# Attention's first unit starts after the first half's maxima, and the query parts are stored from GpSimd's queue

### What is the reference?

```python
def _L1_attn_ref(x, WQ, WK, WV, WO):
    Q = jnp.einsum('bsd,hkd->bhsk', x, WQ)
    K = jnp.einsum('bsd,hkd->bhsk', x, WK)
    V = jnp.einsum('bsd,hkd->bhsk', x, WV)
    scores = jnp.einsum('bhqd,bhkd->bhqk', Q, K) / math.sqrt(d_k)
    causal = jnp.tril(jnp.ones((seq_len, seq_len), dtype=bool))
    scores = jnp.where(causal, scores, -jnp.inf)
    probs = jax.nn.softmax(scores, axis=-1)
    attn = jnp.einsum('bhqk,bhkv->bhqv', probs, V)
    return jnp.einsum('bhsv,hdv->bsd', attn, WO)
...
x = x + _L1_attn_ref(_layernorm(x, axis=-1), ...)
```

### What does the change do?

Ahead of unit 0 stand only the six jobs of its first half and their rows. Unit 0's first four steps hold the fourteen jobs and the rows of its second half, and its other eight steps all maxima of unit 1; every later unit gives all maxima of the next unit. The query stores (24, of 256 KB each) go from SyncE's queue to GpSimd's, ahead of its row loads, with semaphores of their own.

```diff
-    STORES = 16 * (len(Q_ROWS) + len(K_ROWS))
+    STORES = 16 * len(K_ROWS)
...
-            if i:
+            if i > CPB:
                 out.insert(2, ("rows", (i - 1) // CPB, (i - 1) % CPB))
-            return out + ([("rows", u, half)] if i == GROUPS_OF_MAXIMA - 1 else [])
+            return out + ([("rows", u, half)] if i < CPB or i == GROUPS_OF_MAXIMA - 1 else [])
...
-            jobs = (maxima(2) if u == 0 else []) + maxima(2 * u + 3) + maxima(2 * u + 4)
+            early = maxima(1) if u == 0 else []
+            jobs = early + maxima(2 * u + 2) + maxima(2 * u + 3)
...
                     share = (sum(length[:t]) + length[t] * (point + 1) / POINTS) / sum(length)
+                    if early:
+                        first, part = sum(length[:HALF]) / sum(length), sum(cost[:len(early)]) / sum(cost)
+                        share = share / first * part if share <= first else part + (share - first) / (1 - first) * (1 - part)
...
-                    while given < len(jobs) and (sum(cost[:given]) < share * sum(cost) or (t, point) == (NST - 1, POINTS - 1)):
+                    while given < len(jobs) and (sum(cost[:given]) < share * sum(cost) - 1 or (t, point) == (NST - 1, POINTS - 1)
+                                                 or (given < len(early) and (t, point) == (HALF - 1, POINTS - 1))):
...
-        before = maxima(0) + maxima(1)
+        before = maxima(0)
...
                     for x in range(len(K_ROWS)):
                         sp.dma_start(scratch["kx"][b, :, x], parts[:, 1, K_ROWS[x], tok]).then_inc(s_store[b], 16)
-                        sp.dma_start(scratch["qx"][b, :, x], parts[:, 0, Q_ROWS[x], tok]).then_inc(s_store[b], 16)
...
                     if n == 0:
                         sp.wait_ge(s_store[b], STORES)
+                        sp.wait_ge(s_qstore[b], STORES)
...
             @block.gpsimd
             def _(pool):
+                for b in range(BATCH):
+                    pool.wait_ge(s_cut, 2 * CPB * (b + 1))
+                    for x in range(len(Q_ROWS)):
+                        pool.dma_start(scratch["qx"][b, :, x], parts[:, 0, Q_ROWS[x], b * SEQ:(b + 1) * SEQ]).then_inc(s_qstore[b], 16)
                 for k, job in enumerate(all_jobs):
```

### What did one profiled run look like?

One profiled execution on the slowest core, in us unless ns is written; L12 is line 12 of the kernel. 1 busy time (PEld: TensorE's weight loads), 2 busy tenths in 40 slices (PEclk: granted clock), 3 DMA queues, 4 the chain that ended last, 5 costly groups with the idle time before them and its releaser, 6 DMA issues. The chain is left out here.

```text
span 1982.2 us, 26694 instructions
## 1 busy us (share of the span) xinstructions
PE 1591.4 (80%) x9835; PEld 918.4 (46%) x9835; DVE 1380.9 (70%) x1721; ACT 1229.0 (62%) x2290; POOL 535.8 (27%) x368
## 2 busy tenths in 40 slices
PE   5655889898976239799768888888887669999997
PEld 2222444444434114597333333333332348888886
DVE  4885898989864663475687777877772348676765
ACT  5764897979844002253535677776776428878885
POOL 0222887878761017576000000000000000000000
PEclk8886999999996559899868999999998869999999
DMA  2113555454515101364290101111000023111101
GB/s 101 68 68 135 212 170 209 173 209 174 207 65 187 39 27 54 92 170 135 57 287 18 34 18 35 22 30 34 18 19 2 1 98 122 49 54 43 53 11 43
DMA packets 94370, 175.64 MB, mean 89 GB/s; under 512 B 15258, under 2 KB 51354, under 8 KB 92570
## 3 DMA queue, kind: packets, MB, share of 16 engines
q1 hardware_dynamic: 87586, 163.95, 25.8%
q0 software_dynamic: 6656, 10.00, 1.5%
HBM read 130.52 MB, written 42.89 MB: 87 GB/s over the span
## 5 line engine op out<-in xcount | busy, mean ns | idle before, releaser
L1720 ACT ACTIVATE attn_prob<-attn_p_s 128x512 f32<-128x512 f32 (+3 forms) x768 | 334.1, 489 | 180.6 <-PE attn_p_s L1588 105.2
L1784 DVE TENSOR_REDUCE attn_mx<-attn_p_m 128x2 f32<-128x1024 f32 (+2 forms) x320 | 345.7, 1114 | 81.1 <-PE attn_p_m L1616 41.2
L668 POOL TENSOR_TENSOR scan_hc<-scan_h,scan_c_bc 128x1024 f32<-128x1024 f32 x128 | 299.2, 2361 | 92.5 <-DVE scan_h L641 92.1
L641 DVE TENSOR_TENSOR_SCAN scan_h<-scan_decay,scan_p_b 128x1024 f32<-128x1024 f32 x128 | 284.3, 2269 | 3.7 <-POOL scan_hc L668 3.7
L547 PE MATMUL scan_p_y<-scan_hc,main_ident 128*128 128x512 f32 x512 | 252.2, 616 | 40.5 <-POOL scan_hc L668 29.9
L2123 DVE TENSOR_TENSOR experts_gl<-experts_g,experts_gh 128x1024 fp32r<-128x1024 f32 x128 | 156.6, 1223 | 102.7 <-ACT experts_gh L2101 102.6
L587 ACT ACTIVATE scan_dub_t<-scan_du_t,scan_b_t 128x128 f32<-128x128 f32 x640 | 195.2, 389 | 40.4 <-PE scan_p_b L514 40.3
L2097 ACT ACTIVATE experts_g<-experts_p_h,later_b 128x1024 f32<-128x1024 f32 x128 | 143.2, 1118 | 70.8 <-PE experts_p_h L2069 70.8
L1809 POOL DMA_DIRECT2D attn_qs<-attn_mt x64 | 35.8, 564 | 537.7 <-DVE attn_mt L1771 537.7
L1635 PE MATMUL attn_p_s<-attn_qs,attn_ks 51*128 51x512 bf16 (+3 forms) x768 | 132.2, 341 | 60.9 <-ACT attn_prob L1720 59.6
L1652 PE MATMUL attn_p_o<-attn_prob,attn_vp 128*9 128x512 f32 (+3 forms) x1536 | 165.0, 504 | 0.0
(11 more groups left out here) (294 smaller groups left out, 2967.4 us busy)
## 6 DMA issues: line engine op xcount, KB each, us to landing
scan_c_bc<-bc_scratch SPq DMA_DIRECT2D x128, 512.0 KB, 3.8
experts_share<-wt_scratch SPq DMA_DIRECT2D x32, 512.0 KB, 3.8
kx_scratch<-attn_parts SPq DMA_DIRECT2D x24, 256.0 KB, 6.0
qx_scratch<-attn_parts SPq DMA_DIRECT2D x24, 256.0 KB, 5.8
attn_ks<-kx_scratch SPq DMA_DIRECT2D x32, 192.0 KB, 4.1
attn_qs<-qx_scratch SPq DMA_DIRECT2D x64, 96.0 KB, 4.2
slots_scratch<-router_fill SPq DMA_DIRECT2D x4, 1320.0 KB, 9.0
experts_xr<-slots_scratch SPq DMA_DIRECT2D x16, 330.0 KB, 3.4
```

What stands on the lines that cost most here:

```text
L641: dve.tensor_tensor_scan(h[:, n % SLOTS], decay[:, n % DECAYS], p_b[:, slot], 0.0, ALU.mult, ALU.add).then_inc(s_scan, 1)
L668: pool.tensor_tensor(hc[:, n % SLOTS], h[:, n % SLOTS], c_bc[:, n % CRING], ALU.mult).then_inc(s_hc, 1)
L1720: act.activation(prob[:, n % RING, h, 0:CH - q0], p_s[:, e % 3, 0:CH - q0], ACT.Exp, scale=SCALE).then_inc(s_exp, 1)
L1784: dve.tensor_reduce(mx[:, c, :, pairs[0]:pairs[0] + n, qt:qt + 1], p_m[:, x, :, 0:n * wd].rearrange("p g (h w) -> p g h w", h=n), AX.X, AL ...
```

### What were the times without the change?

| | |
|---|---|
| median of 3 runs | 1974.44 us (1972.89 to 1982.39) |
| profiled execution | 1983.96 us, span 1982.2 us |
| attention, first projection to last exponential | about 976 to 1532 us of the span |
| TensorE matmul busy | 80% of the span |
| VectorE busy | 70% |
| ScalarE busy | 62% |
| GpSimd busy | 27% |

### Faster or slower?

Change in run time: +1.2%.

The changed kernel took 1998.5 us (median of 6 runs, 1994.62 to 2009.62) against 1974.5 us before (median of 6, 1969.22 to 1983.09): a ratio of 1.0124, 95% interval 1.0084 to 1.0165. It is slower by some 24 us, which is outside the forecast range of 1964 to 1987. One execution of it, beside the last two experiments, took 3718.6 us and is left out of their ratios. The profiled execution of the changed kernel has a span of 1999.0 us.

What follows compares the result with a forecast made beforehand. It took TensorE, busy about 25 of every 30 us, to pace attention's units. Unit 1 about 2 us later, under 1 us next to last and 0 to 4 us for stores led to 1977 us, range 1964 to 1987.

Steps and rivals of the forecast that it cites:

- the stores of later batches would compete with the first unit's loads: Ahead of unit 0: later batches' query stores on GpSimd's queue compete with its loads; with rows queued behind, 0 to 4 us lost.
- the rows standing behind the stores in one queue: On GpSimd's queue: row loads stand behind the query stores, priced within the same 0 to 4 us lost.
- 8 us gained at the front: Lead-in of unit 0: fourteen reductions leave it, so the first exponential comes at about 1021 instead of 1029.35.
- 9 lost in the first four steps: Unit 0's first four steps: fourteen jobs take 16 us, then 7 us of row wait; 23 us instead of 13.9.
- about 1 in the other eight: Unit 0's other eight steps: 20 jobs instead of about 17 cost up to 3 us, the clock may return 2.
- unit 1 some 2 us later: Start of unit 1: about 2 us later, after the gain at the front and the losses inside unit 0.
- about 1021: Unit 0's first exponential, in us: from 1013.1, 1.5 us for cut and turn, 1 for issue, 4.9 to landing.
- The price of a wait for the rows: Ahead of unit 0's first score and step five: 7 us each in which TensorE and VectorE have nothing to do.
- a few tenths either way: Steady units: the new order inside them can move each by a few tenths of a us in either direction.
- under 1 us for the unit next to last: Unit next to last: six more jobs cost under 1 us, as units have idle time on VectorE.
- the full clock for the last part of unit 0: Unit 0's other eight steps: clock back at full speed by then, returning perhaps 2 of up to 3 us lost.
- the 1963 us given for the other side: Whole kernel: rows landing in 2 us instead of 4.9, earlier clock recovery and a smoother steady order would give 1963 us.

Runs made afterwards that it cites:

- the last two experiments: Kernel before with only batch 0's query stores on GpSimd's queue: 1977.87 us, 1.0000; with only those of batches 1 to 3 there: 1991.19 us, 1.0063.

### Why was the prediction wrong?

**The cause of the outcome.** The changed kernel took 1998.5 us against 1974.5. The move of the query stores to GpSimd's queue and the new order of the maxima in the later units cost about 10 us each in attention, and the early start of the first unit, which was to repay them, cost some more. The profile with which to compare is that of a kernel with the old order of jobs and only batch 0's query stores moved, timed at a ratio of 1.0000 to the kernel before. Against it attention is 24.5 us longer in the changed kernel. Of these, 10.5 us lie ahead of the first reduction to maxima (41.77 us after attention's start against 31.23), 3.3 between it and unit 1, 10.3 from unit 1 to unit 15 (442.5 against 432.2), and 0.3 behind. The timed runs bear out each part, though less exactly. With the query stores put back on SyncE's queue the ratio fell from 1.0124 to 1.0041; the stores moved alone cost 1.0043. The new order alone cost 1.0017, as it also takes six jobs out of unit 0. With that order and the stores on SyncE, the early start cost 4.8 us (1988.21 against 1983.45). Together these come to about 1.0084, the lower end of the interval of the change (1.0084 to 1.0165); what the rest is, if it is not noise, is open.

**The stores: right mechanism, far too small.** The prediction said that the stores of later batches would compete with the first unit's loads, and priced it at 0 to 4 us. It is 11: the first reduction came 41.8 us after attention's start instead of 30.7. This is the first step that failed. The old order on SyncE's queue was more than an order of issue. It kept the stores of batches 1 to 3 behind the loads of units 0 to 2. On a queue of their own they went out from 992.26 us on, as soon as their parts were cut, with batch 0's stores still under way, and took their share twice: batch 0's stores finished later (first load at 1003.41 instead of 999.16), and then the loads themselves took longer (14.2 us from the first load's issue to the first reduction instead of 7.8). Three further runs part it. With all query stores moved and nothing else changed, the first reduction came at 41.9 us. With only batch 0's query stores on GpSimd's queue the time was that of before (ratio 1.0000, 0.9987 to 1.0013); with only those of batches 1 to 3 there the ratio was 1.0063 and the first reduction 13.3 us late. So the queue itself is harmless, and what counts is what was let out early. The Trainium skill, page "DMA: Bandwidth & Descriptors", section "Queues, rings and completion order", says that each DMA engine takes turns between the queues that have work for it, a packet at a time. The trace agrees in kind: from 984 to 1018 us the DMA engines spent 56.0% of their time on GpSimd's queue and 32.5% on SyncE's, where SyncE's had 85.2% before, and two query loads needed 3.09 us to issue instead of 0.90. The other way that the prediction named, the rows standing behind the stores in one queue, cost nothing that shows: the last store had been issued 20 us before the first row load, and the wait for the rows was no longer than with the stores put back (7.1 us against 8.6).

**The early start: about right in sum.** The prediction had 8 us gained at the front, 9 lost in the first four steps, about 1 in the other eight, and unit 1 some 2 us later. With the new order and the stores on SyncE, unit 1 began 3.5 us later with the early start than without it (92.6 and 89.1 us after attention's start), and the kernel took 4.8 us more. The first exponential came 46.4 us after attention's start, where "about 1021" is 44.8. The price of a wait for the rows, about 7 us each time, is an average that came out by luck. From the last reduction to the exponential that needs the rows it was 8.6 us the first time, with the stores put back and the DMA engines full of them, and 5.1 the second; in the changed kernel 7.1 and 5.0. The first four steps were put at 23 us and took 21.2 (1030.90 to 1052.07), with ScalarE idle 6.42 us ahead of step five, and 21.3 with the stores back. The other eight steps of the first unit took 26.7 us where 29.4 were forecast. So the gain at the front goes into the two row loads. During them TensorE idles (4.84 and 2.97 us in the changed kernel) and so does VectorE (5.88 and 4.01 us), since every job of TensorE stands in one order behind the first score. With the stores and the later order left as before and only the first unit changed, the ratio was 1.0040, as unit 0 then holds 40 jobs.

**The order in the steady units: the second step that failed.** The prediction gave "a few tenths either way" a unit, which its sum counts as nothing, and under 1 us for the unit next to last. It had a sign. A unit grew from 30.96 to 31.45 us, and the thirteen units 1 to 13 by 6.7 us together (402.6 to 409.3). One wait that grew is ScalarE's ahead of the output copy, for the last value products (0.47 us, where it was under 0.15); others grew and shrank, and which pairing of job and step makes the difference was not tried. The unit next to last grew by 3.8 us, from 29.5 (1474.13 to 1503.61) to 33.3 (1488.05 to 1521.33), with six jobs more. In both kernels the last maxima are cut and turned just ahead of unit 15's first score, and with the longer list ScalarE idles 2.41 us there instead of 1.18; that is a third of the 3.8 us. The small terms were not small once multiplied by the units.

**The clock.** TensorE's matmuls stop when the projections end, and the granted clock falls to 0.50, 1.2 GHz. Apart from short spells it came back about 80 us after attention's start in the profile before, 84 in the changed kernel's, 71 with the stores put back, and 67 in a run with only batch 0's query stores on GpSimd, which has the order of jobs of before: there unit 0 took 35.5 us instead of 42.2. So the profile before lies some 7 us on the slow side of its own kernel. Against it attention is only 17.8 us longer in the changed kernel (581.9 - 564.1); against the other it is 24.5 us longer (581.9 - 557.4), near the 24.0 between the medians. The forecast counted on the full clock for the last part of unit 0 in either kernel and took the profile before as typical.

**The sum.** The prediction's terms, about 2, under 1 and 0 to 4 us on top of 1974.4, come to 1976.4 to 1981.4. The forecast of 1977 stands at the low end of them, and the 1963 us given for the other side lies outside the stated range.

### What carries over to other kernels?

A queue that holds back work which is not yet needed is a priority: before a transfer is moved to another queue, ask which later transfers it will release early, and what they will share the DMA engines with. An early start needs work for the engines in the wait that it brings; here TensorE and VectorE stood in one fixed order behind a load, and the start that came 7.4 us sooner made the kernel 4.8 us slower. And in a loop of sixteen units, read what a new order does to one steady unit: half a microsecond there came to 6.7 us over thirteen units here.

### What did the runs show that was not expected?

With only batch 0's query stores on GpSimd's queue, those six issued in 3.23 us and the six key stores on SyncE's, beside them, in 7.78, and the first reduction came no earlier than with all twelve on SyncE's (31.2 us after the start against 30.7). A faster issue brought nothing here: the transfers set that time.

The return of the clock moves the kernel by itself. Windows of the kernel before, the granted clock in the third column from the end:

```profile
1045.00:1060.00 15.00, 13.62 (x122) 4.56 (x122) 10.06 (x11) 7.77 (x19) 0.07 (x1) 0.62 0.01 2
```

and of the kernel with only batch 0's query stores on GpSimd, whose attention starts 2.1 us earlier:

```profile
1045.00:1060.00 15.00, 11.48 (x149) 4.87 (x151) 13.73 (x21) 9.69 (x21) 1.12 (x2) 1.00 0.00 1
```

With one order of jobs these two profiled executions differed by 6.7 us in unit 0 (42.2 and 35.5 us). A difference of that size between two single profiles says nothing about a change; the timed ratios and the stretches at full clock do.
